# Half of the key tiles of an attention kernel start from a copied bias, and the row-maximum pass gets PSUM banks of its own

**Profiler page.** How to read it: one execution, slowest core, us unless ns; L and a number is a source line. 1 busy time by engine, 2 the same in 40 slices (tenths; PEclk the granted TensorE clock), 3 DMA queues, 4 the chain that set the end, 5 groups by cost and what they waited for, 6 DMA issues and landing times.

```text
span 505.1 us, 6935 instructions
## 1 busy us (share of the span) xinstructions
PE 473.1 (94%) x2784; PEld 280.2 (55%) x2784; DVE 316.6 (63%) x335; ACT 201.9 (40%) x253; POOL 337.6 (67%) x207
## 2 busy tenths in 40 slices
PE   4989999999999999999999989999999999989932
PEld 4755566566556656655655656555565665534412
DVE  3665475666856566585756657576766668675345
ACT  3333444354344434434434344443443443444410
POOL 4516757696675867867586866878488765767951
PEclk9999999999999999999999999999999999999975
DMA  8400010000100000000100001000100000000101
GB/s 280 133 4 1 21 32 21 13 22 0 32 21 12 22 25 28 1 10 22 32 22 12 21 1 34 19 10 22 32 21 12 1 1 12 1 12 0 53 0 42
DMA packets 14799, 13.41 MB, mean 27 GB/s; under 512 B 1072, under 2 KB 13744, under 8 KB 14768
## 3 DMA queue, kind: packets, MB, share of 16 engines
q1 hardware_dynamic: 14768, 12.98, 8.1%
HBM read 11.93 MB, written 1.05 MB: 26 GB/s over the span
## 4 chain that ended last, share of the span: by engine, by line
PE 88%; DVE 4%; POOL 3%; ACT 2%; DMA 1%; issue 1%; POOLq 0%; SPq 0%; DVEq 0%; ACTq 0%
PE heads L438 22%; PE st L418 19%; PE aux L353 14%; PE aux L377 10%; PE st L396 8%; PE st L424 5%; PE aux L459 5%; POOL ksum L279 3%; PE aux L447 3%; ACT probs L564 2%; PE aux L344 1%; DMA y<-in_x 1%; DVE piece L641 1%; DVE aux L662 1%; DVE stats L688 1%
## 5 line engine op out<-in xcount | busy, mean ns | idle before, releaser
L279 POOL TENSOR_TENSOR ksum<-ksum,probs 128x1024 f32<-128x1024 f32 x96 | 228.4, 2379 | 96.8 <-ACT probs L564 89.6
L564 ACT ACTIVATE probs<-st 128x1024 f32<-128x1024 f32 x128 | 127.1, 1027 | 174.8 <-PE st L424 174.3
L641 DVE TENSOR_REDUCE piece<-st 128x2 f32<-128x1024 f32 x128 | 150.9, 1220 | 57.5 <-PE st L396 57.5
L438 PE MATMUL heads<-probs,v 128*64 128x512 f32 x512 | 124.1, 605 | 0.8 <-ACT probs L564 0.8
L438 PEld LDWEIGHTS heads<-probs,v 128*64 128x64 f32 x512 | 30.8, 136 | 61.2 <-issue 57.6
L279 POOL TENSOR_TENSOR ksum<-probs 128x1024 f32<-128x1024 f32 x16 | 38.2, 2391 | 38.5 <-ACT probs L564 38.5
L418 PE MATMUL st<-q_hi,k_hi 64*128 64x512 f32 x256 | 59.2, 456 | 3.5 <-DVE piece L641 3.1
L662 DVE RECIPROCAL aux<-aux 128x512 f32<-128x512 f32 x16 | 53.9, 3367 | 13.2 <-PE aux L447 13.0
L418 PEld LDWEIGHTS st<-q_hi,k_hi 64*128 64x128 f32 x256 | 24.5, 183 | 62.4 <-DVE piece L641 41.2
L396 PE MATMUL st<-k_hi,q_hi 64*128 64x512 f32 x256 | 49.6, 453 | 3.5 <-ACT probs L564 2.2
L418 PE MATMUL st<-q_lo,k_hi 64*128 64x512 f32 x256 | 51.5, 391 | 0.0
(11 more groups left out here) (69 smaller groups left out, 605.7 us busy)
## 6 DMA issues: line engine op xcount, KB each, us to landing
wqk_raw<-in_L_xattn_W_qs SPq DMA_DIRECT2D x16, 128.0 KB, 2.1
wqk_raw<-in_L_xattn_W_ks SPq DMA_DIRECT2D x16, 128.0 KB, 2.3
ctx_raw<-in_ctx SPq DMA_DIRECT2D x4, 512.0 KB, 7.1
wv_raw<-in_L_xattn_W_vs SPq DMA_DIRECT2D x8, 256.0 KB, 3.2
wo_raw<-in_L_xattn_fc_w SPq DMA_DIRECT2D x16, 128.0 KB, 2.0
y<-in_x SPq DMA_DIRECT2D x2, 512.0 KB, 5.7
out<-y SPq DMA_DIRECT2D x2, 512.0 KB, 2.8
fcb_row<-in_L_xattn_fc_b SPq DMA_DIRECT2D x1, 128.0 KB, 6.9
```

What stands on the lines that cost most here:

```text
L279: eng.tensor_tensor(ksum[n % 2][:, :, :], left[:, :, :], probs[c % 4][:, :, :], ALU.add).then_inc(ksum_done, 1)
L438: last = nc.tensor.matmul(heads[head * DH:(head + 1) * DH, :], v[n // 2 % 2][:, kt, at:at + DH], probs[c % 4][:, head, :], start=(kt == 0) ...
L564: nc.scalar.activation(probs[c % 4][:, :, :], st[c % 2][:, :].rearrange("p (h q) -> p h q", h=2), ACT.Exp).then_inc(exp_done, 1)
L641: nc.vector.tensor_reduce(piece[n % 2][:, half, :, qt], st[s % 2][:, :].rearrange("p (h k) -> p h k", h=2), AX.X, ALU.max, negate=True).th ...
```

**Old kernel.**

| what | value |
|---|---|
| time, median of 3 | 507.67 us (506.11 to 508.15) |
| the profiled execution's own time, and its span | 506.96 us, 505.1 us |
| TensorE busy | 473.1 us, 94% of the span |
| VectorE, ScalarE, Pool busy | 316.6 us (63%), 201.9 us (40%), 337.6 us (67%) |
| chain of work that ended last | TensorE 88%, VectorE 4%, Pool 3%, ScalarE 2%, DMA 1% |
| exponential of one tile on ScalarE, 128 x 1024 | 1,027 ns |
| copy of 128 x 512 out of PSUM on ScalarE | 598 ns |
| granted TensorE clock | 1.00 in the stretches up to 480 us, 0.64 in the last 25 us |

**Reference program.**

```
# x: 2 x 512 x 256 (queries), ctx: 2 x 1024 x 256 (keys, values), 16 heads of 64, float32
attn = softmax(einsum('bqhd,bkhd->bhqk', x @ W_qs, ctx @ W_ks) / 8)
out  = einsum('bhqk,bkhd->bqhd', attn, ctx @ W_vs).reshape(B, Lq, 1024) @ fc_w + fc_b
y    = out + x
return (y - mean(y)) * rsqrt(var(y) + 1e-5) * ln_g + ln_b      # over the last axis, 256
```

**Change tried.** Only even key tiles keep the fourth product that adds minus the maximum. For odd tiles, once in a phase, TensorE spreads `negrow` over all 128 rows (`spread_max`, two matmuls against half-filled matrices of ones), ScalarE copies the result to SBUF (`keep_seed`), and before each odd tile ScalarE copies that into the score bank (`seed_scores`), so that the three products add to what lies there. Sweeps leave the score banks after the first eight: they get one double bank `pair`, which they share with some keys, the outputs, the transposes, the maxima and the seed; queries, values, denominators and the other half of the keys share one bank `single`. The first five groups do three sweeps each, later ones two. The output projection runs two phases behind instead of one. The denominators are copied to SBUF by ScalarE and inverted by VectorE in four parts; Pool, no longer VectorE, multiplies with them and makes the low part of the heads.

```diff
...
-AHEAD = SWEEPS + 2
+FIRST = SWEEPS
+EXTRA = 5
...
-RING = 3
+PAIR, SINGLE = (0, 1), (2,)
...
 
 
+def sweeps_of(gg):
+
+    return [FIRST + 3 * gg + i for i in range(3)] if gg < EXTRA else [2 * gg + FIRST + EXTRA + i for i in range(2)]
+
+
+def spread_group(n):
+
+    return None if n + 1 == PHASES else 3 if n == 0 else 2
+
+
+def turn_group(n):
+
+    return None if n + 1 == PHASES else 3 if n == 0 else 1
+
...
+def uses_before():
+
+    holder, before = {}, {}
+    for key, banks in ORDER:
+        before[key] = sorted({holder[i] for i in banks if i in holder})
+        holder.update((i, key) for i in banks)
+    return before
...
@@ -222,9 +272,11 @@
                 if n + 3 < PHASES:
                     eng.wait_ge(wqk_split, n + 3)
                     load_wqk(n + 3)
-                if n:
-                    eng.wait_ge(wo_split, n)
-                    load_wo(n)
+                if n >= 2:
+                    eng.wait_ge(wo_split, n - 1)
+                    load_wo(n - 1)
+            eng.wait_ge(wo_split, PHASES - 1)
+            load_wo(PHASES - 1)
...
+
+            def normalise(n):
+                eng.wait_ge(heads_kept, n + 1)
+                eng.wait_ge(recip_done, QT * (n + 1))
+                eng.tensor_tensor(o_norm[:, :], o_raw[:, :], den[:, :], ALU.mult).then_inc(norm_done, 1)
+
+            def heads_lo(n):
+                eng.wait_ge(o_hi, n + 1)
+                eng.tensor_tensor(o_part[1][:, :], o_norm[:, :], o_part[0][:, :].bitcast(F32),
+                                  ALU.subtract).then_inc(o_lo, 1)
...
-                if n:
-                    if n >= 2:
-                        eng.wait_ge(aux_done, USE["out", n - 2, 1] + 1)
-                    split_wo(n - 1)
+                if n >= 2:
+                    heads_lo(n - 2)
+                    if n >= 3:
+                        eng.wait_ge(aux_done, USE["out", n - 3, 1] + 1)
+                    split_wo(n - 2)
                 add_chunk(n, 2)
                 add_chunk(n, 3)
-                if n == 2:
-                    start_y(1)
                 if n + 3 < PHASES:
                     eng.wait_ge(aux_done, USE["k", n + 1, 1] + 1)
                     split_wqk(n + 3)
-                for kt in range(4, KT):
-                    add_chunk(n, kt)
-                if n == PAIRS + 1:
+                if n == 2:
+                    start_y(1)
+                add_chunk(n, 4)
+                add_chunk(n, 5)
+                add_chunk(n, 6)
+                if n:
+                    normalise(n - 1)
+                add_chunk(n, 7)
...
+            eng.wait_ge(aux_done, USE["out", PHASES - 3, 1] + 1)
+            split_wo(PHASES - 2)
+            heads_lo(PHASES - 2)
             eng.wait_ge(aux_done, USE["out", PHASES - 2, 1] + 1)
             split_wo(PHASES - 1)
+            normalise(PHASES - 1)
+            heads_lo(PHASES - 1)
             deviation(1)
...
         @block.tensor
         def _(eng):
             def take(key):
 
-                if USE[key] >= RING:
-                    eng.wait_ge(*emptied(ORDER[USE[key] - RING]))
+                for other in BEFORE[key]:
+                    eng.wait_ge(*emptied(other))
                 return bank(key)
 
             def turn(b, g):
@@ -383,17 +455,18 @@
                 n, i = divmod(s, SWEEPS)
                 if n >= PHASES:
                     return
-                qt, half = divmod(i, 2)
-                if i == 0:
-                    eng.wait_ge(qk_hi, 3 * n + 3)
-                if s >= AHEAD:
-                    eng.wait_ge(exp_done, s - AHEAD + 1)
+                half, qt = divmod(i, QT)
+                if qt == 0:
+                    eng.wait_ge(qk_hi, 3 * n + 2 + half)
+                if s >= FIRST:
+                    take(("sweep", s))
                 elif s >= 2:
                     eng.wait_ge(piece_done, s - 1)
                 qh, kh = q[n % 3][0], k[n % 3][0]
+                to = sweep_banks(s)
                 for head in range(2):
                     rows = slice(head * DH, (head + 1) * DH)
-                    last = nc.tensor.matmul(st_bank(s % 2, head), qh[rows, qt * P:(qt + 1) * P],
+                    last = nc.tensor.matmul(to[:, head * 512:(head + 1) * 512], qh[rows, qt * P:(qt + 1) * P],
                                             kh[rows, half * 512:(half + 1) * 512], start=True, stop=True)
                 last.then_inc(sweep_done, 1)
...
+            def spread_max(n):
+                to = take(("seed", n))
+                eng.wait_ge(negrow_done, n + 1)
+                for head in range(2):
+                    last = nc.tensor.matmul(to[:, head * 512:(head + 1) * 512], half_ones[head][:, :],
+                                            negrow[n % 2][:, :, :].rearrange("p t c -> p (t c)"),
+                                            start=True, stop=True)
+                last.then_inc(aux_done, 1)
+
             def scores(c):
                 n, kt = divmod(c, KT)
...
+                if with_seed:
+                    eng.wait_ge(seeded, c // 2 + 1)
+                elif c:
+                    eng.wait_ge(exp_done, c - 1)
                 else:
-                    eng.wait_ge(exp_done, c - 1)
+                    eng.wait_ge(piece_done, FIRST - 1)
                 (qh, ql), (kh, kl) = q[n % 3], k[n % 3]
                 keys = slice(kt * P, (kt + 1) * P)
                 for i, (left, right) in enumerate(((kh, qh), (kl, qh), (kh, ql))):
                     for head in range(2):
                         rows = slice(head * DH, (head + 1) * DH)
-                        nc.tensor.matmul(st_bank(c % 2, head), left[rows, keys], right[rows, :],
-                                         start=(i == 0), stop=False)
-                if kt == 0:
-                    eng.wait_ge(negrow_done, n + 1)
-                for head in range(2):
-                    rows = slice(head * DH, (head + 1) * DH)
-                    last = nc.tensor.matmul(st_bank(c % 2, head), ones_r[rows, :],
-                                            negrow[n % 2][rows, :, :].rearrange("p t c -> p (t c)"),
-                                            start=False, stop=True)
+                        last = nc.tensor.matmul(st_bank(c % 2, head), left[rows, keys], right[rows, :],
+                                                start=i == 0 and not with_seed, stop=i == 2 and with_seed,
+                                                skip_group_check=True)
+                if not with_seed:
+                    if kt == 0:
+                        eng.wait_ge(negrow_done, n + 1)
+                    for head in range(2):
+                        rows = slice(head * DH, (head + 1) * DH)
+                        last = nc.tensor.matmul(st_bank(c % 2, head), ones_r[rows, :],
+                                                negrow[n % 2][rows, :, :].rearrange("p t c -> p (t c)"),
+                                                start=False, stop=True, skip_group_check=True)
                 last.then_inc(st_done, 1)
...
@@ -482,37 +569,41 @@
             sweep(7)
             project_k(1, 1)
             max_rows(0)
-            sweep(8)
-            sweep(9)
-            eng.wait_ge(ones_set, 2)
+            eng.wait_ge(ones_set, 4)
+            spread_max(0)
             for n in range(PHASES):
                 for g in range(BLOCKS):
                     c = KT * n + 2 * g
+                    sweeps = sweeps_of(BLOCKS * n + g)
+                    sweep(sweeps[0])
                     scores(c)
                     scores(c + 1)
+                    sweep(sweeps[1])
                     if g == 0 and prepares(n):
                         project_q(n + 2)
                         project_k(n + 2, 0)
-                    if g == 1 and prepares(n):
+                    if g in (1, 3) and values_of(n):
+                        project_v(values_of(n), 2 * (n % 2) + g // 2)
+                    if g == 2 and prepares(n):
                         project_k(n + 2, 1)
-                    if g in (1, 2) and values_of(n):
-                        project_v(values_of(n), 2 * (n % 2) + g - 1)
-                    if g == 2 and turns_second(n):
+                    if g == turn_group(n):
+                        max_rows(n + 1)
+                    if g == 1 and n >= 2:
+                        project_out(n - 2, 0)
+                        project_out(n - 2, 1)
+                    if g == spread_group(n):
+                        spread_max(n + 1)
+                    if g == 3 and turns_second(n):
                         turn(1, 2 * (n - 1))
-                    if g == 3:
-                        if n:
-                            project_out(n - 1, 0)
-                            project_out(n - 1, 1)
-                        if n + 1 < PHASES:
-                            max_rows(n + 1)
-                        if turns_second(n):
-                            turn(1, 2 * (n - 1) + 1)
-                    sweep(c + AHEAD)
```

(200 more changed lines are left out.)

84 lines of the change are left out of this document (21 added, 63 removed).

**After the run.** Slower: a run takes 0.64% more time than it did.

The changed kernel takes 510.42 us (median of 10, 509.53 to 512.0) against 507.52 us for the kernel before (median of 10): a ratio of 1.0064, 95% interval 1.0048 to 1.008. It is slower, by 2.9 us. The profiled execution of the changed kernel has a span of 508.4 us, 3.3 us over that of the kernel before.

A forecast was written before the change was run, and what follows sets the result against it. TensorE was taken to bound the kernel from 59 to 480 us, dependencies both ends. Kernel before, middle gain, third sweeps, seed start and end summed as 507.7 - 7 + 6 + 1 + 7 = 514.7 us, range 506 to 522.

The forecast's parts named there:

- the gain in the middle: TensorE, 59 to 480 us: 64 dropped passes save 14.7 us, 32 full-height seed matmuls cost 7.8; 7 us saved.
- the losses at both ends: Start: third sweeps about 6 us and the seed of phase 0 about 1 us; end: about 7 us.
- the seed's start: In phase 0 the seed puts its copy ahead of the next sweep, adding about 1 us.
- Third sweeps, put at 6 us: First five groups: next group's sweep in the same double bank waits for a 1.22 us reduction and hand-off, about 6 us.
- The end, put at 7 us: Pool-bound stretch around and after the last add, with work ahead of the last denominators: grows by about 7 us.
- The multiplication ahead of the last add: At the end, phase 14's multiplication on Pool comes before the last add, 1.3 us.
- The rest was put at 5.8 us: After the last add: weight split 1.1, low part 1.3, projection 1.6, copy 0.6, two Pool passes at 1.3 instead of 0.7.
- Small waits within the phases: Waits for the double bank within each phase, second output half behind the maxima: nothing to 4 us more.

The follow-up runs named there:

- One kernel with the same seed and the same two waits of 1.2 us: Changed kernel, but VectorE instead of Pool multiplies the heads with the inverted denominators and makes their low part: 535.68 us, ratio 1.0543.

**Why the prediction was wrong in size.**

The forecast was 514.7 us, slower by 7 us; the kernel is slower by 2.9 us (510.42 against 507.52 us, ratio 1.0064). The direction and both places of loss were right. The step that failed is the gain in the middle: 7 us in the sum, 14.5 us in the traces. That the total missed by only 4 us is in part luck, since the losses at both ends were put too low as well, together by 3.7 us.

- **Main cause of the outcome.** From the second group of phase 1 to the last group of phase 13 the changed kernel gains 14.5 us. It loses 8.7 us ahead of that and 9.0 us behind it (1.3 up to the last add on Pool, 7.7 from there), in the profiled executions. Three numbers larger than the result decide it together. With the reductions of the third sweeps cut short the kernel took 506.14 us, and with the last denominators ahead of the output projection of phase 14 it took 505.51 us; either step turns the change into a gain of about 0.35% over the kernel before. Both together were not tried.
- **Gain in the middle, put at 7 us, measured 14.5.** The sum counted passes (a pass is two 64-row matmuls side by side): 64 dropped at 0.23 us, 32 full-height matmuls added at 0.24 us, which is 0.43 us a phase. Measured is 0.90 us a phase (28.73 to 27.83). Without the seed, all else as changed, a phase took 28.16 us: the seed brings 0.33 us, a little less than forecast, and the layout 0.57 us, which the sum did not have.
- **What the layout does.** Before, the sweeps stood apart from the scores, with a projection between, so TensorE changed twice more per group between 64-row and full-height matmuls. Inside a block of 64-row passes two starts are 0.23 us apart, at its two ends 0.32 or 0.33 us, so a block costs some 0.20 us beyond its passes; one block fewer in each of four groups makes 0.80 of the 0.95 us that scores and sweeps became cheaper in a phase, and the other 0.15 stays open. The new layout gives back some 0.4 us a phase in the projections. With the value projection put between scores and second sweep again, one group took 0.14 us longer where nothing waited. The Trainium skill, TensorEngine Tiling (Array Packing), Key Properties, says that changing the tiling mode drains TensorE; the trace is in line with it, with 0.14 us for one more leaving and re-entering, though it shows the longer distance and not a drain.
- **The rest of the 14.5 us.** Some 1.9 us lies in phases 1 to 3, where two transposes now stand together, and about 1.6 us at the row statistics of the first batch element, where TensorE waited 1.5 us for a reduction before and no longer does; phase 9 gains 0.3 us less than the others. These are read from the traces and were not tried alone.
- **The seed as a whole** changed nothing: 510.03 us without it and 510.42 with it, within the intervals of both. It costs 4.4 us up to phase 1, where its chain (maxima, spread, copy, copy into the scores) holds TensorE idle, and gives back 3.9 us behind it. In the profiled execution the granted clock also falls, to 0.76 as a mean from 33 to 40 us, with 1.00 in the kernel without a seed. One kernel with the same seed and the same two waits of 1.2 us had 1.00 there and reached the first value products 1.4 us earlier. The forecast put 1 us on the seed's start.
- **Third sweeps, put at 6 us.** Right: five waits, 6.7 us; cutting the reduction removed 5.2 us of waiting and 4.3 us of time.
- **The end, put at 7 us, measured 9.0.** Right in its parts, short in size because the clock was not counted. The multiplication ahead of the last add was put at 1.3 us, and the loss up to there is 1.3 us. The rest was put at 5.8 us and measured 7.7: TensorE had idled 7 us for Pool, the granted clock was 0.50 from 480 to 489 us, the projection of phase 14 took 2.9 us where the sum had 1.6, and the denominators took 1.93 us where the kernel before needed 1.30 and the sum had no growth.
- **Small waits within the phases, put at nothing to 4 us in all.** They came, and where the forecast named them: the second half of the output projection waits for the maxima to be read, 0.23 us in each of 12 phases, 2.8 us. The busy time hides them (149.64 of the 150 us from 90 to 240 us), since the record of such a matmul lasts 0.28 us, while two of them start 0.12 us apart. The 14.5 us are what is left after them. More waits are near: a sweep moved by one projection in ten groups made the kernel 8.7 us slower.

**What to carry to other kernels.**

Count not only passes but changes between kinds of passes: the layout that puts the 64-row matmuls of a group next to each other was worth more here (0.57 us a phase, net) than dropping every second bias product (0.33 us). Look for small waits in the distance between two starts and not in the busy share. A change that deepens a pipeline is paid for at both ends, so price the first and last phase from their own order of instructions; here the order of a few calls at the end was worth 4.9 us. Before work moves between Pool and VectorE, see where its operands lie.

**What the runs showed of the hardware.**

A VectorE operation with both operands in SBUF waited for Pool. Moved to VectorE, the 128x512 multiplication had a median of 2.63 us and a minimum of 0.69 us. In 13 of 16 cases it started while an add ran on Pool, and it always ended 0.55 us after that add. In the kernel before, with the denominators in PSUM, the same multiplication took 0.70 us all 16 times, though an add ran on Pool beside it 15 times. The Trainium skill, SBUF — State Buffer, Who interferes with whom, says that a VectorE instruction with two SBUF inputs contends with a Pool instruction that reads SBUF, under an exclusive lock; the trace agrees, with 1.94 us of delay (2.63 - 0.69).

After two idle pieces of 1.21 us at the start the passes of two 64-row matmuls started 0.43 us apart for some 2 us, at a granted clock of 0.50 (1.2 GHz), where they otherwise start 0.23 us apart. In another execution the same two idle pieces were followed by a granted clock of 1.00.
